# Block pooling of an attention and convolution block on eight Trainium2 cores: 28 accumulating matmuls of the transposed image with indicator matrices in place of vector additions, and the first loads in another order

## The chip, the cores and the metric

One Trainium2 chip (trn2), all eight cores. The image batch has two images; four cores share one image, and each computes one quarter of its output. The cores don't talk to each other. The metric is the device time of the slowest core in microseconds (us), lower is better.

## The reference

Two images of 128 channels and 56x56 pixels. What is computed, cut to its steps:

```
x    = x + depthwise3x3(x, pos_w) + pos_b
feat = x as [pixels, 128];  Q = feat
blk  = mean of feat over each 8x8 block           # 49 blocks, 128 channels
scores = lin(gelu(lin(blk, s1)), s2);  idx = top_4(scores)
y_cmp = attention(Q, blk, blk)                    # 8 heads of 16
y_sel = attention(Q, blk[idx], blk[idx])
y_win = attention(Q, 7x7 window around each pixel)
g     = softmax(lin(layernorm(Q), g_w))           # 3 gates per pixel
y     = g0*y_cmp + g1*y_sel + g2*y_win + Q
t     = depthwise3x3(lin(y, pin_w));  x1, x2 = halves of t
out   = layernorm(y + lin(gelu(x1) * x2, pout_w))
```

All arithmetic that matters here is float32. The change touches only how `blk` is computed. The mean over a block of x after the 3x3 convolution is a weighted sum of nine block sums of the raw x, each over the block shifted by (dy, dx), with zeros outside the image; the weights are the nine taps of the channel.

## The kernel before

Everything is written out by hand: each engine has its own instruction stream, and semaphores order them. A core holds its quarter with its halo (XQ, 33x33 pixels) and, since the block means need the whole image, the whole image too (XF, 128 channels by 3,136 pixels). The program has a first stage, in which features, keys, queries and block means are made, and a long window stage, in which a table of step numbers (`jobs_at`, lines 313 to 347) fixes for every job the step and the PSUM bank.

Loads. SyncE (SP) issues, in this order, the vectors (vec), the constants (cst, 267 columns: identity, head masks and others), the first weights (W, 384 columns), the other weights, the rows and eight mask DMAs, of which the last two wait for GpSimd's memsets (`slack`, line 379). ScalarE issues XQ and then XF on its own queue (lines 837, 838).

The features. VectorE computes the convolution for the left 18 columns of the features from XQ as two scalings, 16 fused multiply-adds and two edge copies (lines 1027 to 1039, semaphore `feat_left`).
Keys and queries. The quarter is worked in four bands of rows (three of 8, one of 5). `project(t)` (line 585) makes a band's queries and keys on TensorE; `first_part`, `residual`, `second_part` and `third_part` on ScalarE, VectorE, ScalarE and GpSimd split them into three bf16 parts, and SyncE's `place(t)` (line 387) moves the parts to the rows of Q and K with 12 DMAs per band. `project(t)` waits for the residuals of band t - 2, whose banks it takes. project(0) stands between the sixth and the seventh of the nine taps on TensorE, behind a small matmul for the gate weights (line 608), which reads the centring matrix `cenw` = identity - 1/128 that GpSimd makes (line 433). `values(t, bank)` (line 594) makes the window values of two bands.

Pooling. GpSimd adds halves of the 8-pixel runs of XF (line 448, 1,568 outputs per partition), VectorE adds further to sums over 8 columns and their shifted versions (lines 1053 to 1061), then over 8 rows and their shifted versions (lines 1065 to 1071), multiplies by the nine taps (1072), adds them (1073), and scales (1074, `blk_ready`). The four residuals of VectorE stand between these steps; residual(2) and residual(3) come behind line 1074. In all, pooling is 14 operations on VectorE and one on GpSimd.

Behind `blk_ready`. TensorE's first job is "block" (line 700), which also waits for all the masks, `slack` and the other weights. ScalarE then applies the GELU of the scores (890) and does second_part(2) and second_part(3), VectorE ranks the scores, picks four blocks and makes their keys and values in small steps (`choose`, lines 1092 to 1125); `masked` (line 1080) writes the block keys with the head masks (line 1087). SyncE issues place(0) and place(1), then waits for `blk_ready` and loads the taps of the second convolution into XF's memory (line 408, 1,152 KB, broadcast to all partitions), since XF is free then. GpSimd makes the convolution's weights from them in eight operations (lines 487 to 503) once its third parts and one copy are done. The dense window stage starts with line 807, one warm-up matmul in step 0; from there TensorE works through 32 steps of window attention with the other jobs between them, and at the end the convolution (line 757) and the last norm.

Of the kernel before, what the change touches and what calls it, by code (L numbers as in the profile page):

```python
# [15 lines left out]
C = 128  # L16
# [113 lines left out]
NC32 = CSUM + C  # L130

def shape_constants():
# [38 lines left out]
def build(nc, xq, xf, wts, vecs, rows, dwr, c32, cmask, out):  # L172
    ctx = ExitStack()
    with ctx:
# [18 lines left out]
        epsc = sb("epsc", [128, 1])  # L193
        identb = sb("identb", [128, 128], BF16)
# [18 lines left out]
        S4 = WTB[:, 9 * C:9 * C + PIX // 2].rearrange("p (r b c) -> p r b c", b=NBS, c=BLOCK // 2)  # L213
# [6 lines left out]
        XF = sb("XF", [128, PIX])  # L220
# [143 lines left out]
        def _(sp):  # L364
            sp.dma_start(vec[:], vecs).then_inc(sem("vec_loaded"), 16)
            sp.dma_start(cst[:], c32).then_inc(sem("cst_loaded"), 16)
            sp.dma_start(W[:, 0:WFIRST], wts[:, 0:WFIRST]).then_inc(sem("wqkv_loaded"), 16)
            sp.dma_start(W[:, WFIRST:], wts[:, WFIRST:]).then_inc(sem("w_loaded"), 16)
# [38 lines left out]
            sp.wait_ge(sem("blk_ready"), 1)  # L407
# [14 lines left out]
        def _(pool):  # L422
# [3 lines left out]
            g.memset(meanw[:], 1.0 / C).then_inc(sem("consts"), 1)  # L426
            g.memset(epsc[:], EPS).then_inc(sem("consts"), 1)
# [53 lines left out]
            def weights(step):  # L481
                pin2 = bc(w("pin", HID, HID).unsqueeze(1), [128, 3, HID])
                half2 = bc(halfpin[:].unsqueeze(1), [128, 3, HID])
                if step == 0:
                    pool.wait_ge(sem("taps_loaded"), 16)
                    pool.wait_ge(sem("w_loaded"), 16 * 2)
                    ins = g.tensor_scalar(halfpin[:], w("pin", HID, HID), 0.5, None, ALU.mult)
# [88 lines left out]
        def _(pe):  # L576
# [791 lines left out]
```

## Time and profile before

| | us |
|---|---|
| median of 3 runs | 162.66 |
| lowest and highest of them | 161.56, 163.55 |
| profiled execution: span of its slowest core (core 6) | 161.9 |
| profiled execution: shortest span of a core (core 7) | 152.0 |
| profiled execution: its own time beside the span | not given |
| TensorE busy, share of the span | 77% |
| VectorE, ScalarE, GpSimd busy | 70%, 39%, 43% |

The span runs from a core's first to its last instruction; the time is taken from outside and holds the span of the slowest core. Busy shares are means over the whole span. The rows that follow show single stretches; PE is TensorE, PEld its weight loads, DVE VectorE, ACT ScalarE, POOL GpSimd, and SPq the issuing of DMAs by SyncE. L and a number is a line of the kernel.

### The profile page before, as it was taken

The page shows a single profiled execution, that of the slowest core. Times are in us where ns is not written, and L with a number is a line of the kernel's source. Part 1 is how long each engine was busy: PE and PEld are TensorE (multiplying, and loading weights), DVE is VectorE, ACT ScalarE, POOL GpSimd, SP SyncE. Part 2 cuts the span into 40 slices and gives each one's busy share as a digit, 9 for nine tenths or more (in the row PEclk, how much of TensorE's full clock was granted, in tenths as well). Part 3 has the DMA queues.
Part 4 walks back from the last instruction along what each step waited for, and adds up shares of the span by engine and source line. Part 5 has one row for each costly group of instructions (what it writes and reads, how often), then busy time and mean ns, then how long its engine had stood idle before and what let it go on. Part 6 is the DMA issues. An engine that isn't in the chain of part 4 may idle for free.

```text
span 161.9 us, 2728 instructions; the slowest of 8 cores (152.0 to 161.9 us)
## 1 busy us (share of the span) xinstructions
PE 124.3 (77%) x948; PEld 87.0 (54%) x948; DVE 113.1 (70%) x254; ACT 63.7 (39%) x146; POOL 68.8 (43%) x111
## 2 busy tenths in 40 slices
PE   6309977277368509999799998899999996799850
PEld 2004534246247306665565666577778895696630
DVE  0199039998986986965992789632499997997023
ACT  3025157244601001456446642473563364120381
POOL 2029964030869960000890214023244986873100
PEclk9965999655555556999999999999999999655996
DMA  4999998657606400014200000000000000000002
GB/s 97 240 288 272 178 166 145 153 148 128 261 18 155 104 0 0 4 36 102 68 4 1 1 4 2 0 5 0 4 0 0 0 4 0 0 2 0 0 0 99
DMA packets 10746, 10.89 MB, mean 67 GB/s; under 512 B 5486, under 2 KB 10222, under 8 KB 10350
## 3 DMA queue, kind: packets, MB, share of 16 engines
q1 hardware_dynamic: 10446, 8.57, 22.7%
q10 hardware_dynamic: 288, 2.16, 4.8%
q8 instruction: 7, 0.11, 0.3%
q14 instruction: 5, 0.04, 0.1%
HBM read 6.16 MB, written 0.40 MB: 41 GB/s over the span
## 4 chain that ended last, share of the span: by engine, by line
PE 47%; DVE 22%; POOL 13%; DMA 6%; issue 5%; ACT 4%; SPq 0%; POOLq 0%; DVEq 0%; ACTq 0%
PE banks L757 13%; DMA cst<-in_c 6%; PE banks L830 4%; PE banks L794 4%; PE banks L813 3%; PE banks L730 3%; POOL cgw L433 3%; PE banks L777 3%; DVE wn L1216 3%; DVE KM L1087 3%; POOL XQ L465 2%; POOL WT L448 2%; PE banks L785 2%; PE banks L791 2%; PE banks L750 2%
## 5 line engine op out<-in xcount | busy, mean ns | idle before, releaser
L927 ACT ACTIVATE P<-banks 126x480 f32<-126x480 f32 (+5 forms) x32 | 14.5, 452 | 31.7 <-PE banks L813 31.7
L1188 DVE SCALAR_TENSOR_TENSOR AC<-T,vec,AC 128x224 f32<-128x224 f32 (+7 forms) x48 | 26.5, 620 | 0.0
L757 PE MATMUL banks<-D,WT 128*128 128x196 f32 (+2 forms) x144 | 24.2, 333 | 1.1 <-POOL D L534 1.0
L757 PEld LDWEIGHTS banks<-D,WT 128*128 128x128 f32 x144 | 22.7, 226 | 2.4 <-issue 1.6
L478 POOL TENSOR_TENSOR Pn<-Ex,rg 121x392 f32<-121x392 f32 (+1 forms) x14 | 7.3, 541 | 35.8 <-DVE rg L1159 35.8
L777 PE MATMUL banks<-K,Q 126*64 126x196 bf16 (+2 forms) x128 | 9.3, 287 | 9.6 <-DVE G L1233 6.1
L1216 DVE TENSOR_REDUCE wn<-banks 128x4 f32<-128x784 f32 (+2 forms) x16 | 13.6, 884 | 3.2 <-PE banks L777 3.1
L615 PE MATMUL banks<-XQ,WT 128*128 128x448 f32 (+1 forms) x18 | 9.2, 664 | 6.5 <-ACT WT L844 6.5
L777 PEld LDWEIGHTS banks<-K,Q 126*64 126x64 bf16 x128 | 6.2, 130 | 12.7 <-issue 9.3
L452 POOL TENSOR_TENSOR pk<-pr,pk 128x722 bf16<-128x722 f32 (+1 forms) x4 | 5.8, 1469 | 14.7 <-ACT pk L855 14.7
L830 PE MATMUL banks<-P,Vw 126*17 126x120 f32 (+5 forms) x256 | 10.7, 243 | 0.0
L615 PEld LDWEIGHTS banks<-XQ,WT 128*128 128x128 f32 x18 | 4.2, 242 | 11.5 <-issue 10.7
L813 PE MATMUL banks<-Q,K 128*128 128x120 bf16 (+5 forms) x128 | 10.3, 202 | 0.0
L813 PEld LDWEIGHTS banks<-Q,K 128*128 128x128 bf16 x128 | 8.0, 98 | 4.3 <-issue 2.1
L969 ACT ACTIVATE mb<-banks 128x392 f32<-128x392 f32 (+2 forms) x12 | 4.6, 384 | 10.5 <-PE banks L757 10.5
L1142 DVE TENSOR_REDUCE mx<-banks 121x8 f32<-121x392 f32 (+1 forms) x14 | 4.6, 372 | 5.7 <-PE banks L730 5.5
L942 ACT ACTIVATE gsq<-banks 121x384 f32<-121x384 f32 (+1 forms) x3 | 1.3, 419 | 15.9 <-PE banks L741 8.6
L794 PE MATMUL banks<-PT,VP 106*128 106x242 f32 (+1 forms) x32 | 6.8, 356 | 0.3 <-issue 0.3
L591 PE MATMUL banks<-FP,W 128*128 128x232 f32 (+1 forms) x8 | 2.8, 434 | 5.3 <-DVE pr L1048 4.3
L730 PE MATMUL banks<-Af,FQ 128*121 128x424 f32 x14 | 6.8, 568 | 0.0
L1035 DVE SCALAR_TENSOR_TENSOR FP<-XQ,vec,FP 128x224 f32<-128x224 f32 (+5 forms) x16 | 6.8, 497 | 0.0
L433 POOL TENSOR_TENSOR cgw<-cst,meanw 128x128 f32<-128x128 f32 x1 | 4.4, 4402 | 5.4 <-DMA cst<-in_c 5.4
(221 smaller groups left out, 278.0 us busy)
## 6 DMA issues: line engine op xcount, KB each, us to landing
K<-pk SPq DMA_DIRECT2D x18, 122.5 KB, 2.4
XF<-in_xf ACTq DMA_DIRECT2D x1, 1568.0 KB, 12.7
XF<-in_dwr SPq DMA_DIRECT2D x1, 1152.0 KB, 8.0
W<-in_wts SPq DMA_DIRECT2D x1, 1056.0 KB
Q<-pk SPq DMA_DIRECT2D x18, 58.0 KB, 2.1
K<-in_cmask SPq DMA_DIRECT2D x3, 245.0 KB, 14.4
K<-pk SPq DMA_DIRECT2D x6, 96.2 KB, 2.3
XQ<-in_xq ACTq DMA_DIRECT2D x1, 544.5 KB, 7.0
```

The costliest lines, as they stand in the source:

```text
L433: g.tensor_tensor(cenw, ident, meanw[:], ALU.subtract).then_inc(sem("cenw"), 1)
L478: g.tensor_tensor(dst, src, by, ALU.mult).then_inc(sem("c_norm"), 1)
L615: last = mm(dst[:, lo:, :], diag[:, t, :], XQ[:, lo + dy:FS + dy, LEFT + dx:FS + dx], start=(n == 0), stop=(n == 8), skip_group_check=True)
L730: last = mm(bank(b0, QT, SC), FQ[:, QT * n:QT * (n + 1)], Af[:], start=False, stop=True, skip_group_check=True)
L757: last = mm(bank(b0, C, zn, zn * at0), WT[:, dy, part, C * grp:C * (grp + 1)], D[h][:, part, dy:dy + OUT, :].rearrange("p r c -> p (r c)") ...
L777: last = mm(PS[MQ * e:MQ * (e + 1), b0 + p // 2, p % 2 * keys:(p % 2 + 1) * keys], Q[t][0:SHIFT0, q0:q0 + MQ], K[t][0:SHIFT0, first:first ...
L794: last = mm(bank(b0, C, QT * GROUPS[n][1]), VP[:, j, :], PT[n][:, j, :], start=(j == 0), stop=(j == PAIRS - 1))
L813: last = mm(PS[:, SCORE_BANKS[q % 2], g * n:(g + 1) * n], K[t][:, first:first + 128], Q[t][:, q0:q0 + n], start=True, stop=True)
L830: last = mm(PS[QUAD * g:QUAD * g + VH, PRODUCT_BANK, at0:at0 + n], Vw[t][0:BROWS[b] * KR[t], b, 4 * u + g, :], P[p % 4][0:BROWS[b] * KR[t] ...
L927: a(P[q % 4][0:keys, 0:n], bank(SCORE_BANKS[q % 2], keys, n), ACT.Exp, scale=SCALE).then_inc(sem("w_exp"), 1)
L1188: ve.scalar_tensor_tensor(out=o, in0=src, scalar=v(V_DW + 9 * grp + SIDE_TAPS[k]), in1=o, op0=ALU.mult, op1=ALU.add).then_inc(sem(f"conv{g ...
L1216: ve.tensor_reduce(wn[t % 2][:, :, c].rearrange("p (b j) -> p b j", j=2), src, AX.X, ALU.max, negate=True).then_inc(free, 1)
```

## The change

The block sums come from TensorE. The host passes the whole image transposed: 28 chunks, each of two image rows (112 pixels on the partitions) by 128 channels. A constant matrix in cst, whose entries are 0 and 1, says for each of the 112 pixels to which of the shifted blocks it belongs. 28 matmuls, with the chunk as the stationary operand and 63 or 84 columns of that matrix as the moving one, accumulate all 441 sums (49 blocks by nine shifts) per channel in one PSUM bank. Every block row has four chunks; the first and the last of them also add to the block row above or below. VectorE then multiplies the 441 sums, read from PSUM, by the taps, adds and scales. TensorE does the 28 matmuls in three groups, of 10, 10 and 8, between project(1), project(2), project(3) and the two `values`.

With it: cst is loaded in two parts, 139 columns first, the rest (128 columns for the window sums and 231 for the indicators) behind the first weights; the image is loaded by SyncE, in two DMAs, ahead of the other weights, and no longer by ScalarE; project(0) and the gate product stand behind all nine taps; cenw is one ScalarE activation (identity with a bias of -1/128) behind the diagonals; the DMA of the taps waits for the pooled sums and not for `blk_ready`; residual(2) comes ahead of the weighting on VectorE; a wait for the gate weights' bank moves ahead of the first chunk. The diff, with the changes of constants and of memory that only follow from this cut short:

```diff
+POOLK = 2 * SIDE
+CHUNKS = PIX // POOLK
+EACH = CHUNKS // NBS
+DXB = 3 * NBS
+POOLN = (4 * DXB, 3 * DXB, 3 * DXB, 4 * DXB)
+POOLC = (0, 4 * DXB, 4 * DXB, 7 * DXB)
+CPOOL = CSUM + C
+NC32 = CPOOL + 11 * DXB
...
-            sp.dma_start(cst[:], c32).then_inc(sem("cst_loaded"), 16)
+            sp.dma_start(cst[:, 0:CSUM], c32[:, 0:CSUM]).then_inc(sem("cst_loaded"), 16)
             sp.dma_start(W[:, 0:WFIRST], wts[:, 0:WFIRST]).then_inc(sem("wqkv_loaded"), 16)
+            sp.dma_start(cst[:, CSUM:], c32[:, CSUM:]).then_inc(sem("w_loaded"), 16)
+            sp.dma_start(XF[0:POOLK, :], xf[:, 0:(CHUNKS - EACH) * C]).then_inc(sem("xf_loaded"), 16)
+            sp.dma_start(XG[0:POOLK, :], xf[:, (CHUNKS - EACH) * C:]).then_inc(sem("xg_loaded"), 16)
             sp.dma_start(W[:, WFIRST:], wts[:, WFIRST:]).then_inc(sem("w_loaded"), 16)
...
-            sp.wait_ge(sem("blk_ready"), 1)
+            sp.wait_ge(sem("pooled"), 1)
             sp.dma_start(XF[:, 0:9 * HID], bc(dwr, [128, 9 * HID])).then_inc(sem("taps_loaded"), 16)
...
+            g.memset(negc[:], -1.0 / C).then_inc(sem("consts"), 1)
...
-            pool.wait_ge(sem("cst_loaded"), 16)
-            pool.wait_ge(sem("consts"), 2)
-            g.tensor_tensor(cenw, ident, meanw[:], ALU.subtract).then_inc(sem("cenw"), 1)
...
-            pool.wait_ge(sem("xf_loaded"), 16)
-            x4 = XF[:].rearrange("p (r b c) -> p r b c", b=NBS, c=BLOCK)
-            g.tensor_tensor(S4, x4[:, :, :, 0:4], x4[:, :, :, 4:8], ALU.add).then_inc(sem("s_steps"), 1)
...
             for n, t in enumerate([4] + SIDE_TAPS):
-                if n == 6:
-                    pe.wait_ge(sem("cenw"), 1)
-                    pe.wait_ge(sem("gate_rows"), 1)
-                    mm(bank(EARLY_BANK, C, 3), cenw, gw[:], start=True, stop=True).then_inc(sem("gate_w"), 1)
-                    pe.wait_ge(sem("wqkv_loaded"), 16)
-                    pe.wait_ge(sem("feat_left"), 1)
-                    project(0)
...
+            def pool_chunks(lo, hi):
+                for n in range(lo, hi):
+                    y, j = divmod(n, EACH)
+                    at0, c0, width = 9 * NBS * y, POOLC[j], POOLN[j]
+                    if j == 0 and y:
+                        at0 -= DXB
+                    elif j == 0:
+                        c0, width = c0 + DXB, width - DXB
+                    if j == EACH - 1 and y == NBS - 1:
+                        width -= DXB
+                    source, at = (XF, n) if y < NBS - 1 else (XG, j)
+                    last = mm(bank(EARLY_BANK, C, width, at0), source[0:POOLK, C * at:C * (at + 1)], cst[0:POOLK, CPOOL + c0:CPOOL + c0 + width],
+                              start=(n == 0), stop=(n == CHUNKS - 1), skip_group_check=True)
+                return last
+
+            pe.wait_ge(sem("cenw"), 1)
+            pe.wait_ge(sem("gate_rows"), 1)
+            mm(bank(EARLY_BANK, C, 3), cenw, gw[:], start=True, stop=True).then_inc(sem("gate_w"), 1)
+            pe.wait_ge(sem("wqkv_loaded"), 16)
             pe.wait_ge(sem("feat_left"), 2)
+            project(0)
             pe.wait_ge(sem("feat_right"), 2)
             project(1)
+            pe.wait_ge(sem("w_loaded"), 16 * 3)
+            pe.wait_ge(sem("xf_loaded"), 16)
+            pe.wait_ge(sem("gate_w_read"), 1)
+            pool_chunks(0, 10)
             project(2)
             values(0, VALUE_BANKS[0]).then_inc(sem("vals"), 1)
+            pool_chunks(10, 20)
             project(3)
             values(1, VALUE_BANKS[1]).then_inc(sem("vals"), 1)
-            pe.wait_ge(sem("w_loaded"), 16 * 2)
+            pe.wait_ge(sem("xg_loaded"), 16)
+            pool_chunks(20, CHUNKS).then_inc(sem("pooled"), 1)
...
             act.dma_start(XQ, xq).then_inc(sem("xq_loaded"), 16)
-            act.dma_start(XF[:], xf).then_inc(sem("xf_loaded"), 16)
...
+            act.wait_ge(sem("consts"), 3)
+            a(cenw, ident, ACT.Identity, bias=negc[:]).then_inc(sem("cenw"), 1)
             a(identb[:], ident, ACT.Copy).then_inc(sem("identb"), 1)
...
-            dve.wait_ge(sem("s_steps"), 1)
-            link(ve.tensor_tensor(S4[:, :, :, 0:2], S4[:, :, :, 0:2], S4[:, :, :, 2:4], ALU.add))
             residual(0)
...
             residual(1)
...
-            link(ve.tensor_tensor(VSw[:], VS[:].rearrange("p d k n -> p (d k) n"), bc(c1[:, 0:9].unsqueeze(2), [128, 9, NBLK]), ALU.mult))
-            link(ve.tensor_reduce(blk[:], VSw[:].rearrange("p t n -> p n t"), AX.X, ALU.add))
+            residual(2)
+            dve.wait_ge(sem("pooled"), 1)
+            sums = bank(EARLY_BANK, C, 9 * NBLK).rearrange("p (y t b) -> p y b t", y=NBS, t=9)
+            by = bc(c1[:, 0:9].unsqueeze(1).unsqueeze(1), [128, NBS, NBS, 9])
+            link(ve.tensor_tensor(VSw[:].rearrange("p (y b) t -> p y b t", y=NBS), sums, by, ALU.mult))
+            link(ve.tensor_reduce(blk[:], VSw[:], AX.X, ALU.add))
             ve.tensor_scalar(blk[:], blk[:], 1.0 / BLOCK ** 2, v(V_POSB), ALU.mult, ALU.add).then_inc(sem("blk_ready"), 1)
-            residual(2)
             residual(3)
```

## Rows read from the trace of the kernel before

**Rows 1.** The page, core 6: clock and bytes in 40 slices of 4.05 us
```profile
PEclk9965999655555556999999999999999999655996
...
GB/s 97 240 288 272 178 166 145 153 148 128 261 18 155 104 0 0 4 36 102 68 4 1 1 4 2 0 5 0 4 0 0 0 4 0 0 2 0 0 0 99
```

**Rows 2.** Spans and mean granted clocks of the cores
```profile
core 0: 157.6 us, clock 0.853
...
core 6: 161.9 us, clock 0.834
```

**Rows 3.** Chain that ended last, core 6: start us, us, what
```profile
1.19 10.00 DMA cst<-in_c
11.27 4.40 POOL cgw L433
...
19.46 3.48 POOL WT L448
```

**Rows 4.** Timeline, core 6, 0 to 24 us: start, us, engine, line, count
```profile
7.87 0.77 DVE L1028 TENSOR_SCALAR FP<-XQ,c,vec 128x352 f32<-128x352 f32 x2 [1.91 <-DMA XQ<-in_xq]
...
11.82 6.72 PE L615 MATMUL banks<-XQ,WT 128*128 128x448 f32 x12 [6.48 <-ACT WT L844]
...
15.83 0.20 DVE L1039 COPY FP<-FP 128x63 f32<-128x63 f32 x1
...
18.52 0.64 PE L591 MATMUL banks<-FP,W 128*128 128x232 f32 x2
...
19.87 2.43 PE L615 MATMUL banks<-XQ,WT 128*128 128x448 f32 x6
...
20.77 0.69 SPq L392 DMA_DIRECT2D Q<-pk  x1
...
22.34 0.65 ACT L874 ACTIVATE FP<-banks,vec 128x448 f32<-128x448 f32 x1 [1.60 <-PE banks L615]
...
23.31 0.63 PE L591 MATMUL banks<-FP,W 128*128 128x232 f32 x2 [1.01 <-ACT FP L875]
```

**Rows 5.** Timeline, core 6, 24 to 38 us
```profile
26.50 1.04 PE L598 MATMUL banks<-W,FB 128*126 128x128 f32 x8
...
34.58 1.26 SPq L392 DMA_DIRECT2D Q<-pk  x2
34.76 0.62 DVE L1072 TENSOR_TENSOR VSw<-VS,c 128x441 f32<-128x441 f32 x1
...
36.39 0.25 DVE L1074 TENSOR_SCALAR blk<-blk,vec 128x49 f32<-128x49 f32 x1
...
37.83 0.60 SPq L408 DMA_DIRECT2D XF<-in_dwr  x1
```

**Rows 6.** Timeline, core 6, 42 to 65 us
```profile
45.86 0.86 POOL L487 TENSOR_SCALAR halfpin<-W 128x256 f32<-128x256 f32 x1 [1.53 <-DMA XF<-in_dwr]
...
55.88 3.55 POOL L503 TENSOR_TENSOR WT<-WT,halfpin 128x768 f32<-128x768 f32 x2
55.98 3.49 DVE L1087 TENSOR_TENSOR VM<-kv,cst 128x16 f32<-128x16 f32 x2
59.39 0.15 DVE L1233 COPY G<-banks 121x9 f32<-121x9 f32 x1
...
64.40 0.39 PE L807 MATMUL banks<-warm 128*128 128x512 bf16 x1
```

**Rows 7.** Core 0, lines 1074 and 807: durations ns, first and last start
```profile
L1074 DVE TENSOR_SCALAR blk<-blk,vec x1: 251/251/251, 34.7 to 34.7; 128x49 f32<-128x49 f32 x1
...
L807 PE MATMUL banks<-warm x1: 471/471/471, 59.8 to 59.8; 128*128 128x512 bf16 x1
```

**Rows 8.** DMA issues, core 6: out<-in, count, KB, us to landing
```profile
XF<-in_xf ACTq DMA_DIRECT2D x1, 1568.0 KB, 12.7
```

**Rows 9.** Core 6, line 757: timeline, then chain that ended last
```profile
139.13 7.95 PE L757 MATMUL banks<-D,WT 128*128 128x84 f32 x36 [1.04 <-POOL D L534]
...
151.64 1.30 PE banks L757 x12
```

More of the change, by code:

```diff
@@ L142, in shape_constants @@
         c[QUAD * (m // QUAD) + DH, CSUM + m] = 1
+    row, col = np.arange(POOLK) // SIDE, np.arange(POOLK) % SIDE
+    for j in (0, 1, EACH - 1):
+        first = -1 if j == 0 else 0
+        for n in range(POOLN[j] // NBS):
+            dy, dx = divmod(n + 3 * first, 3)
+            r, x = row + 2 * j - BLOCK * (dy // 3) - (dy % 3 - 1), dx - 1
+            for b in range(NBS):
+                inside = (r >= 0) & (r < BLOCK) & (col - x >= BLOCK * b) & (col - x < BLOCK * (b + 1))
+                c[0:POOLK, CPOOL + POOLC[j] + NBS * n + b] = inside
     parts = []
@@ L193, in build @@
         epsc = sb("epsc", [128, 1])
+        negc = sb("negc", [128, 1])
         identb = sb("identb", [128, 128], BF16)
@@ L638, in _ @@
                         pe.wait_ge(sem("blk_ready"), 1)
-                        pe.wait_ge(sem("gate_w_read"), 1)
                     elif first_banks:
@@ L1049, in residual @@
                                             op0=ALU.add, op1=ALU.subtract).then_inc(sem("residual"), 1)
-            dve.wait_ge(sem("s_steps"), 1)
-            link(ve.tensor_tensor(S4[:, :, :, 0:2], S4[:, :, :, 0:2], S4[:, :, :, 2:4], ALU.add))
             residual(0)
-            link(ve.tensor_tensor(S[:, 1, :, :], S4[:, :, :, 0], S4[:, :, :, 1], ALU.add))
-            x4 = XF[:].rearrange("p (r b c) -> p r b c", b=NBS, c=BLOCK)
-            ve.tensor_tensor(S[:, 0, :, :], S[:, 1, :, :], x4[:, :, :, BLOCK - 1], ALU.subtract)
@@ L1059, in _ @@
-            link(ve.tensor_tensor(S[:, 2, :, :], S[:, 1, :, :], x4[:, :, :, 0], ALU.subtract))
-            ve.tensor_tensor(S[:, 0, :, 1:], S[:, 0, :, 1:], x4[:, :, 0:NBS - 1, BLOCK - 1], ALU.add)
-            link(ve.tensor_tensor(S[:, 2, :, 0:NBS - 1], S[:, 2, :, 0:NBS - 1], x4[:, :, 1:, 0], ALU.add))
-            residual(1)
-            s4 = S[:].rearrange("p k (y r) b -> p (k y) r b", r=BLOCK)
-            vs = VS[:].rearrange("p d k (y b) -> p d (k y) b", b=NBS)
-            link(ve.tensor_reduce(vs[:, 1, :, :], s4.rearrange("p n r b -> p n b r"), AX.X, ALU.add))
@@ L1066, in _ @@
-            ve.tensor_tensor(vs[:, 0, :, :], vs[:, 1, :, :], s4[:, :, BLOCK - 1, :], ALU.subtract)
-            link(ve.tensor_tensor(vs[:, 2, :, :], vs[:, 1, :, :], s4[:, :, 0, :], ALU.subtract))
-            s5 = S[:].rearrange("p k (y r) b -> p k y r b", r=BLOCK)
-            v5 = VS[:].rearrange("p d k (y b) -> p d k y b", b=NBS)
-            ve.tensor_tensor(v5[:, 0, :, 1:, :], v5[:, 0, :, 1:, :], s5[:, :, 0:NBS - 1, BLOCK - 1, :], ALU.add)
-            link(ve.tensor_tensor(v5[:, 2, :, 0:NBS - 1, :], v5[:, 2, :, 0:NBS - 1, :], s5[:, :, 1:, 0, :], ALU.add))
@@ L1347 @@
         in_maps.append({
-            "xq": a["x"][m][:, sr, sc][:, 0:XS, 0:XS], "xf": a["x"][m].reshape(C, PIX), "wts": wts, "vecs": vc, "rows": rows,
+            "xq": a["x"][m][:, sr, sc][:, 0:XS, 0:XS], "xf": a["x"][m].reshape(C, CHUNKS, POOLK).transpose(2, 1, 0).reshape(POOLK, CHUNKS * C), "wts": wts, "vecs": vc, "rows": rows,
             "dwr": dwc[:, HID:].reshape(1, 9 * HID), "c32": c32, "cmask": cmask})
```

11 lines of the change are left out of this document (4 added, 7 removed).

## The prediction

> **What bounds the kernel now.** Read the page first, then the spans by core, the chain that ended last, and the timeline of the stretch that the change touches. The page shows TensorE's granted clock at full level (2.4 GHz) from 16 to 28 us and at half (1.2 GHz) from about 31 to 61 us, and DMA bytes running high until 16 us [rows 1]. Core 6 is the slowest, with 161.9 us; core 0 needs 157.6 us [rows 2].
>
> Core 6's chain starts with the constants: cst lands at 11.19 us, and GpSimd's cgw and then the first pooling addition (line 448, ending at 22.9 us) follow [rows 3]. The timeline shows what else hangs on that landing. XQ lands at 7.87 us, and VectorE builds the left features until 16.03 us. TensorE can start the nine taps of the right features only at 11.82 us; project(0) starts at 18.52 us between the sixth and the seventh tap, the last three taps end at 22.3 us, ScalarE writes the right features, and project(1) starts at 23.31 us [rows 4]. VectorE meanwhile works off the pooling, and blk_ready comes at 36.64 us (36.39 + 0.25) [rows 5].
>
> Behind blk_ready stands a serial stretch of small steps (score, rank, chosen blocks, keys) up to TensorE's line 807, the start of the dense window stage, at 64.40 us: 27.8 us. Its last part runs beside GpSimd's eight tap-weight operations, from 45.86 us (when the taps' DMA lands) to 59.43 us. There two tiny VectorE additions (line 1087, 16 elements) take 3.49 us and end with GpSimd's last one (55.88 + 3.55); the next VectorE instruction starts at 59.39 us [rows 6]. Where this goes better, as on core 0, blk_ready at 34.95 us and line 807 at 59.8 us stand 24.85 us apart [rows 7]. From line 807 to the end core 6 takes 161.9 - 64.4 = 97.5 us and core 0 takes 157.6 - 59.8 = 97.8 us. So the time is the start of line 807 on the latest core, plus 97.5 us; nothing in the change touches what is behind that point. I count on core 6.
>
> **The change part by part.** Let T be the start of project(0) on TensorE, 18.52 us now [rows 4].
>
> *The early loads.* XF, 1,568 KB, now goes out on ScalarE's queue right behind XQ and lands 12.7 us after its issue [rows 8], so it is under way in just the time in which cst (133 KB) waits on the other queue. Afterwards XF stands behind cst's first part (139 of 267 columns) and the first weights in SyncE's own queue, and only XQ is ahead of or beside cst. Bounds for the landing of cst: at best with XQ, 7.9 us, at worst as now, 11.19 us. I take 8.0, since all bytes ahead of it are then XQ, vec and 71 KB. A rule weighs against this. The Trainium skill, DMA: Bandwidth & Descriptors, section Issuing engines are not separate DMA queues, says that DMAs run on the same 16 engines whichever engine issues them, and that several issuers only save issue time. By it, taking XF off ScalarE's queue would move nothing, and cst would land at 11.2 us as before; that is the first rival's case. Here the order changes too, and that is why I don't follow it.
>
> The taps: 18 passes, which cost 2.43 / 6 = 0.40 us each at full clock and 6.72 / 12 = 0.56 us in the mixed stretch [rows 4]: 7.3 to 10.1 us. From 8.5 us (landing plus the first diagonal) they end at 15.8 to 18.6 us. The gate product, moved behind them, costs 0.5 us at most. cenw is now one ScalarE activation of diagonal size behind the nine diagonals, long done by then; GpSimd loses the 4.4 us of cgw and the 3.5 us of line 448, which frees nothing that is late. project(0) also needs the left features at 16.03 us. So T is 16.1 to 19.1 us; I take 16.9.
>
> *From T to the pooled sums, on TensorE.* ScalarE's first part ends 2.25 us after T (SyncE's first place starts then, 20.77 us), and its two right-feature writes until project(1) take 0.97 us (22.34 to 23.31) [rows 4]; T + 3.2 us. What TensorE does then: project(1) and project(2) at 1.35 us each (18.52 to 19.87), project(3), with 530 columns against 722, at 1.0 us [rows 4], and two times values at 1.04 us [rows 5]: 5.8 us. The steps that they wait for (residual 0 and 1, band_keys 0 and 1) no longer queue behind pooling on VectorE and are done in time.
>
> Added: 28 float32 matmuls, 56 passes, each with a fresh 128-column weight load and 63 or 84 moving columns. The same shape exists: line 757 with 84 columns takes 1.30 / 12 = 0.108 us per pass at full clock and 7.95 / 36 = 0.221 us at half [rows 9]. The longer passes of values take 0.13 us [rows 5]. 56 passes cost 6.0 us (0.108) to 7.3 us (0.13) at full clock, and 12.4 us at half. TensorE was at full clock from 16 to 28 us before [rows 1] and gets more work there now: I take 6.3 us. cst's second part, XF and the remaining weights must have landed by T + 4.6 = 21.5 us. All loads ahead are 3.7 MB; the page's slices add up to 0.39 + 0.97 + 1.17 + 1.10 = 3.63 MB by 16.2 us [rows 1], so about 16.5 us, with 5 us of cover. If the rate with one queue were only 170 GB/s, as after 16 us, the last would land at 7.9 + 2.4/0.17 = 22 us and cost 0.5 us.
>
> *VectorE.* Eleven of its 14 pooling operations go; weighting, sum and scale stay, 34.76 to 36.64 us = 1.9 us [rows 5], plus 0.2 us for the semaphore. The weighting reads PSUM now; I leave its price between 0.6 and 0.9 us inside the 1.9. So blk_ready = T + 3.2 + 5.8 + 6.3 + 0.2 + 1.9 = T + 17.4 = 34.3 us, 2.3 us earlier than 36.64. Break-even: with T = 16.9, pooling on TensorE may cost 8.6 us.
>
> *SyncE's queue.* The taps' DMA is issued when place(0) and place(1) have gone out (24 DMAs at 1.26 / 2 = 0.63 us [rows 5]), not at blk_ready. It went at 37.83 us [rows 5]; now it goes at T + 2.25 + 15.1 + 0.3 = T + 17.7 = 34.6 us, and the new wait for the pooled sums (T + 15.5) is over by then. It lands 8.0 us later as before (37.83 to 45.86) [rows 5, 6], at 42.6 us. GpSimd's operations last 13.6 us and end at 56.2 us.
>
> *Line 807.* Bounds: blk_ready + 24.85 = 59.2 us (core 0's distance), blk_ready + 27.8 = 62.1 us (core 6's). Since VectorE was held to GpSimd's end, its 5.0 us from there (59.43 to 64.40) give 61.2 us as a ceiling of its own. I take 60.9 us, 3.5 us earlier. The rest, 97.5 us, stays.
>
> The sum: 161.9 - 3.5 = 158.4 us of span. The profiled execution's own time isn't given beside its span; the median of the runs shown, 162.66 us, is 0.8 us above the span. 158.4 + 0.8 = 159.2 us.
>
> **The rivals.**
>
> *The constants come no earlier.* If cst still lands at 11.2 us, the taps end at 11.82 + 6.72 + 2.43 = 21.0 us, T is 21.4, blk_ready 38.8, and the taps' DMA is issued at 39.1 us. GpSimd ends at 60.7 us and line 807 starts at 63.7 to 65.7 us: 162.0 to 164.0 us, no change that can be told. For it: bytes ahead are bytes ahead, whatever the queue. Against it: XF moves over 100 GB/s while cst waits.
>
> *Slower: pooling at half clock.* One mechanism: the 56 passes are bound by weight loads and cost 12.4 us if the granted clock is 1.2 GHz there, as it was from about 31 us on [rows 1]. blk_ready becomes T + 23.5 = 40.4 us, line 807 about 67 us, the time 166 us. It decides where pooling exceeds 8.6 us, a mean of 0.154 us per pass. Against it: TensorE's gaps before 28 us get shorter, not longer.
>
> *Faster than forecast: good phases.* If the taps run at full clock throughout, T is 16.1 and blk_ready 33.5 us; if VectorE also slips between GpSimd's operations as on core 0, line 807 starts at 58.4 us, and the time is 156.7 us. Against it: the time is that of the latest of eight cores, and one of them will catch GpSimd badly.
>
> **How the numbers follow.** The forecast's case (blk_ready 1.3 to 3.5 us earlier, time 158.0 to 160.9) gets 0.56, half of it beyond 2%; good phases (155.5 to 158.0) 0.20; constants no earlier, or gains lost to small waits (160.9 to 164) 0.18; slower by the half clock 0.06. Two per cent, about what a measurement of this kernel can tell from no change, is 3.25 us, that is 159.4 us; the forecast lies just beyond it. Faster by over 2%: 0.28 + 0.20 = 0.48; within: 0.28 + 0.18 = 0.46; slower: 0.06. The range leaves out the best of the good phases and the worst of the other two: 156.7 to 162.3 us.
>
> **What would show each step.** Right: the first of line 615's taps starts near 8.5 us, project(0) near 17; 56 passes with 63 to 84 columns take 6 to 7 us in three groups at clock 1.0; blk_ready near 34.3 on core 6; the taps' DMA issued near 34.6; line 807 near 61, and 97.5 us from there. Wrong: cst at 11 us; passes of 0.2 us; TensorE waiting for XF or the weights ahead of the first chunk; line 1087 held for longer than before, so that blk_ready is early and line 807 isn't; or the cores' latest one having got no earlier start.

## The result: slower, by its latest cores

The changed kernel takes 165.63 us (median of 4 runs, 164.92 to 166.14) where the kernel before took 163.11 us beside it (4 runs): ratio 1.0223, 95% interval 1.0139 to 1.0306. So it is slower; that it is so by more than 2% isn't shown. Some executions of every kernel here run with the cores of a part of the chip at a lower granted clock and take longer, and the ratios and intervals leave these out, while the medians hold them. Forecast were 159.2 us and a range of 156.7 to 162.3. The profiled execution took 164.92 us with a span of 163.1. First the spans by core:

```profile
core 0: 155.7 us, clock 0.884
core 1: 151.1 us, clock 0.910
core 2: 163.1 us, clock 0.837
core 3: 157.1 us, clock 0.875
core 4: 161.3 us, clock 0.855
core 5: 159.7 us, clock 0.874
core 6: 155.5 us, clock 0.885
core 7: 150.0 us, clock 0.910
```

Five of the eight cores are below their span in the trace of the kernel before, and core 6, on which the forecast was worked out, went from 161.9 [rows 2] to 155.5 us. But cores 2 and 4, formerly 159.2 and 154.3 us, now take 163.1 and 161.3. The time is the latest core's, so a change that helps most cores is slower. Which cores are late varies: in the other three executions the slowest were cores 1, 3 and 5.

Core 6 is what was predicted. Its rows for the pooling passes (duration min/median/max in ns, first and last start) and for line 839, the former line 807:

```profile
L637 PE MATMUL banks<-cst,XF x48: 221/275/293, 20.1 to 29.3; 112*128 112x63 f32 x26, 112*128 112x84 f32 x22
...
L839 PE MATMUL banks<-warm x1: 607/607/607, 57.6 to 57.6; 128*128 128x512 bf16 x1
```

A matmul's duration there includes its place in TensorE's pipeline; the cost of a pass is read from the timeline, where twenty of them take 2.34 us. Against the kernel before [rows 4, 5, 7]: the first tap starts at 7.3 us, not 11.82; blk's last operation at 31.8, not 36.39; line 839 at 57.6, not 64.40. On core 2, the slowest, line 839 starts 7.9 us later than on core 6 (of its matmul only the weight load is on record):

```profile
L839 PEld LDWEIGHTS banks<-warm x1: 95/95/95, 65.5 to 65.5; 128*128 128x128 bf16 x1
```

Core 2, the slowest, from 5 to 24 us (timeline: start, us, engine, line, count, idle before):

```profile
5.16 3.92 DVE L1061 TENSOR_SCALAR FP<-XQ,c,vec 128x352 f32<-128x352 f32 x2
...
5.57 6.98 PE L622 MATMUL banks<-XQ,WT 128*128 128x448 f32 x18 [0.83 <-ACT WT L875]
...
8.38 0.56 POOL L460 MEMSET Vw<- 126x544 f32 x1
...
8.99 6.79 DVE L1068 SCALAR_TENSOR_TENSOR FP<-XQ,vec,FP 128x310 f32<-128x310 f32 x16
...
16.35 0.63 PE L605 MATMUL banks<-FP,W 128*128 128x232 f32 x2 [3.68 <-DVE FP L1072]
...
19.38 1.14 PE L605 MATMUL banks<-FP,W 128*128 128x232 f32 x2 [1.48 <-ACT FP L908]
```

Three things are to be seen here. VectorE's two scalings, 0.77 us in the kernel before [rows 4], take 3.92 us and end just after GpSimd's last memset (8.38 + 0.56). The second of them takes 3,537 ns of it. TensorE's 18 tap passes, now started at 5.57 us, are over at 12.5 us at full clock. So TensorE idles 3.68 us ahead of project(0), and 1.48 us ahead of project(1), whose first two passes then take 1.14 us against project(0)'s 0.63: half clock (1.2 GHz). The page's clock line, in slices of 4.08 us, and the next rows of the timeline:

```profile
PEclk9999655696555555999999999999999999755997
```
```profile
21.94 4.37 PE L637 MATMUL banks<-cst,XF 112*128 112x63 f32 x20
...
28.62 1.91 PE L612 MATMUL banks<-W,FB 128*126 128x128 f32 x8
...
35.71 1.04 PE L637 MATMUL banks<-cst,XG 112*128 112x84 f32 x8
36.78 0.36 SPq L427 DMA_DIRECT2D XF<-in_dwr  x1
...
38.09 0.25 DVE L1093 TENSOR_SCALAR blk<-blk,vec 128x49 f32<-128x49 f32 x1
...
55.98 3.57 POOL L517 TENSOR_TENSOR WT<-WT,halfpin 128x768 f32<-128x768 f32 x2
56.08 3.50 DVE L1105 TENSOR_TENSOR KM<-kv,cst 128x16 f32<-128x16 f32 x2
```

The first twenty passes take 4.37 us (0.22 each, the half-clock price of [rows 9]), the first values 1.91 us against 1.04 [rows 5]. blk comes 21.7 us after project(0) on this core, 16.0 us after it on core 6.

### The profile page after: what moved, and what is told of

Same layout as the page of the kernel before. It is cut to its first block, busy times and chain, and to the rows that moved or that the text cites. A ratio compares the mean times of both kernels' runs of the same rounds, so it can differ in the third digit from the quotient of the medians.

```text
span 163.1 us, 2826 instructions; the slowest of 8 cores (150.0 to 163.1 us)
## 1 busy us (share of the span) xinstructions
PE 131.9 (81%) x1003; PEld 96.0 (59%) x1004; DVE 105.8 (65%) x243; ACT 64.3 (39%) x147; POOL 60.7 (37%) x110
## 4 chain that ended last, share of the span: by engine, by line
PE 59%; DVE 21%; POOL 6%; ACT 5%; issue 4%; DMA 2%; POOLq 0%; DVEq 0%; ACTq 0%
PE banks L789 13%; PE banks L637 5%; PE banks L862 4%; DVE FP L1068 4%; PE banks L826 4%; PE banks L845 3%; PE banks L606 3%; PE banks L612 3%; PE banks L809 3%; PE banks L762 3%; DVE wn L1234 3%; DVE KM L1105 3%; POOL XQ L479 2%; DVE FP L1061 2%; DMA vec<-in_vecs 2%
## 5 line engine op out<-in xcount | busy, mean ns | idle before, releaser
L960 ACT ACTIVATE P<-banks 126x480 f32<-126x480 f32 (+5 forms) x32 | 14.5, 453 | 32.0 <-PE banks L845 31.8
L492 POOL TENSOR_TENSOR Pn<-Ex,rg 121x392 f32<-121x392 f32 (+1 forms) x14 | 7.3, 544 | 36.8 <-DVE rg L1177 36.8
L1081 DVE SCALAR_TENSOR_TENSOR pr<-banks,vec,pk 128x232 f32<-128x232 f32 (+3 forms) x8 | 4.5, 567 | 10.5 <-ACT pk L884 10.5
L884 ACT ACTIVATE pk<-banks,vec 128x232 bf16<-128x232 f32 (+3 forms) x8 | 4.3, 543 | 13.4 <-PE banks L605 10.3
L637 PEld LDWEIGHTS banks<-cst,XF 112*128 112x128 f32 x48 | 8.4, 267 | 1.0 <-issue 1.0
L637 PE MATMUL banks<-cst,XF 112*128 112x63 f32 (+1 forms) x48 | 8.2, 346 | 0.0
L622 PE MATMUL banks<-XQ,WT 128*128 128x448 f32 (+1 forms) x18 | 7.0, 540 | 0.8 <-ACT WT L875 0.8
L605 PE MATMUL banks<-FP,W 128*128 128x232 f32 (+1 forms) x8 | 3.3, 509 | 5.2 <-DVE FP L1072 3.7
```

Of the source, the lines that this page charges most:

```text
L492: g.tensor_tensor(dst, src, by, ALU.mult).then_inc(sem("c_norm"), 1)
L622: last = mm(dst[:, lo:, :], diag[:, t, :], XQ[:, lo + dy:FS + dy, LEFT + dx:FS + dx], start=(n == 0), stop=(n == 8), skip_group_check=True)
L637: last = mm(bank(EARLY_BANK, C, width, at0), source[0:POOLK, C * at:C * (at + 1)], cst[0:POOLK, CPOOL + c0:CPOOL + c0 + width], start=(n = ...
L960: a(P[q % 4][0:keys, 0:n], bank(SCORE_BANKS[q % 2], keys, n), ACT.Exp, scale=SCALE).then_inc(sem("w_exp"), 1)
```

## The experiments

All are small edits, timed beside the kernel before, whose median lay between 163.3 and 163.8 us in every group of runs.

**a1: GpSimd's memsets behind VectorE's scalings.**
```
+            pool.wait_ge(sem("pos0"), 1)
+            pool.wait_ge(sem("pos1"), 1)
             g.tensor_copy(n1rep[:], bc(v(V_N1B), [128, QT]))...
```

> The changed kernel, but GpSimd waits for VectorE's first two feature operations (line 1061) before its copies and memsets. Theory (VectorE's first feature operations are held by GpSimd's memsets, which the earlier constants let start at 5 us; so project(0) comes up to 3.9 us behind the last tap, TensorE idles, its clock falls to half and pooling costs double on that core): line 1061 takes 0.77 us on every core again and not 1.6 to 3.9, the left features are ready 0.8 to 3.1 us earlier, the gap ahead of project(0) stays under 1.5 us, all pooling passes run at full clock, no core has blk_ready after 34 us, and the time is about 159 us, 4 faster than before. Rival (the clock falls because of the pooling's own load, whatever is ahead of it): one or two cores still pool at half clock and the time stays at 164 to 166 us.

161.93 us, ratio 0.9894 (0.9845 to 0.9942). The scalings take 0.39 and 0.46 us on every core (core 2's first row below), no core has blk after 34 us, and in the profiled execution no core pooled at half clock. The hold and what hangs on it is so shown. It cost 3.7 us by the two medians, and 5.4 us by the two ratios (1.0223 and 0.9894 of 163.3 us). The forecast of about 159 us for this run missed: it is only 1.4 us below the kernel before. VectorE's tap operations (line 1070, two SBUF inputs) run beside the memsets unstretched, fifteen of them in 6.47 us, 0.43 us each:

```profile
6.94 0.77 DVE L1063 TENSOR_SCALAR FP<-XQ,c,vec 128x352 f32<-128x352 f32 x2
7.62 6.47 DVE L1070 SCALAR_TENSOR_TENSOR FP<-XQ,vec,FP 128x310 f32<-128x310 f32 x15
...
9.02 0.10 POOL L456 MEMSET FQ<- 128x6 f32 x1
...
11.79 0.56 POOL L462 MEMSET Vw<- 126x544 f32 x1
```

The Trainium skill, SBUF — State Buffer, section SBUF: two separate sides, says that VectorE and GpSimd share a port pair that one of them holds alone for an instruction: VectorE needs it in its two-port modes, and with two SBUF inputs only against a GpSimd operation that reads SBUF. That memsets hold a scaling and not a tap operation agrees with it. By that text a hold would last one memset, 0.56 us at most; on core 2 of the changed kernel it outlasted a whole train of memsets, 3.5 us, and the measurement decides. It isn't always so: on core 0 the scaling was through after 1.15 us (at 6.98 us), with the memsets running on until 9.33. What tells the two cases apart no run shows.

**a2: fillers ahead of project(0), memsets left as they are.**
```
+            for n in range(8):
+                mm(bank(PRODUCT_BANK), warm[:, 0:C], warm[:], start=True, stop=True)
             pe.wait_ge(sem("wqkv_loaded"), 16)
             pe.wait_ge(sem("feat_left"), 2)
             project(0)
```

> The changed kernel with eight bf16 warm-up matmuls (128x512, about 1.7 us) on TensorE between the gate product and project(0); the features are as late as in the changed kernel. Theory (idle TensorE ahead of project(0) lets the clock fall): the longest idle stretch shrinks from 3.9 to about 2 us, no core pools at half clock, and although cores with a short gap get project(0) up to 1.7 us later, the slowest core gains: 160 to 162 us. Rival (late features themselves cost the time, not the clock): the slowest core stays at 163 us of span, 165 us.

162.80 us, ratio 0.9896 (0.9810 to 0.9982), which can't be told from a1. Both expectations missed: cores 1, 5 and 7 still pooled at half clock, and the time lies above 160 to 162 us and below 165. Core 5 did so with no gap ahead of project(0) at all; its idle time stood elsewhere:

```profile
13.26 1.89 PE L645 MATMUL banks<-warm 128*128 128x512 bf16 x8
14.99 0.56 PE L605 MATMUL banks<-FP,W 128*128 128x232 f32 x2
...
17.89 0.66 PE L605 MATMUL banks<-FP,W 128*128 128x232 f32 x2 [1.48 <-ACT FP L910]
...
21.75 4.53 PE L637 MATMUL banks<-cst,XF 112*128 112x63 f32 x20 [2.33 <-DMA row<-in_rows]
```

TensorE waits 2.33 us for row. The first passes need only XF and the constants' second part, but the change hung those constants on the semaphore of the remaining weights and rows. I had looked at the gap ahead of project(0) alone; the gap ahead of the passes can bring the fall too.

**a4: project(0) back between the sixth and seventh tap.** The gate product and project(0) stand where the kernel before has them; all else is as changed.
```
+                if n == 6:
+                    pe.wait_ge(sem("cenw"), 1)
+                    pe.wait_ge(sem("gate_rows"), 1)
+                    mm(bank(EARLY_BANK, C, 3), cenw, gw[:], start=True, stop=True).then_inc(sem("gate_w"), 1)
+                    pe.wait_ge(sem("wqkv_loaded"), 16)
+                    pe.wait_ge(sem("feat_left"), 1)
+                    project(0)
                 pe.wait_ge(sem("diag"), n + 1)
```

> The changed kernel with the gate product and project(0) back between the sixth and the seventh tap. Theory: six taps end 2 us earlier than nine did and TensorE then waits for the left features as long as 6 us on cores where the constants land early, so more cores fall to half clock than the two of eight seen: 165 to 168 us. Rival (moving project(0) behind the taps is what costs): 160 to 162 us.

163.72 us (161.78 to 165.34, 5 runs), which can't be told from the kernel before. Both expectations missed. TensorE did wait for the left features, up to 5.55 us, but every core pooled at full clock: on five of the eight cores the fall came earlier, on project(0) and the three taps behind it. On core 0 these six passes take 3.15 us, and 2.43 in [rows 4]:

```profile
18.28 3.15 PE L629 MATMUL banks<-XQ,WT 128*128 128x448 f32 x6
```

By the time of the passes TensorE had been busy again. They start at 22.4 to 26.1 us and blk comes at 34.1 to 37.7, so what the passes gain is spent on the later start.

**b1: the kernel before with the early loads alone.** XF goes out on SyncE behind the first weights.
```
+            sp.dma_start(XF[:], xf).then_inc(sem("xf_loaded"), 16)
             sp.dma_start(W[:, WFIRST:], ...)
...
-            act.dma_start(XF[:], xf).then_inc(sem("xf_loaded"), 16)
```

> The kernel before with one part of the change alone: the whole image is loaded on SyncE's queue behind the first weights, not on ScalarE's queue behind XQ; constants in one piece, pooling on VectorE and GpSimd as before. Theory: the constants land at 5 to 8 us instead of 9 to 12, and the early constants alone buy nothing, since the left features bound project(0): GpSimd's centring matrix and memsets now run into VectorE's first feature operations, and TensorE stands idle between the sixth tap and project(0): 162 to 166 us. Rival (the early constants are the gain of the change and pooling on TensorE its loss): 159 to 161 us.

160.51 us, ratio 0.9828 (0.9756 to 0.9901): 2.8 us faster than before, where I had expected nothing. The reordered loads are a gain, and what the change does beside them then made the kernel slower. The scalings take 0.39 and 0.46 us here on seven cores (0.56 on the eighth), though the constants are as early: GpSimd still waits for cst and makes cgw ahead of its memsets. So what let the memsets run into the scalings is that this wait was taken from GpSimd, not the early constants by themselves. The hold shows once more, now from GpSimd's first pooling addition, on core 0 and, a copy earlier, on core 1:

```profile
12.51 3.50 POOL L449 TENSOR_TENSOR WT<-XF 128x1568 f32<-128x1568 f32 x1 [1.28 <-DMA XF<-in_xf]
12.70 3.36 DVE L1039 COPY FP<-FP 128x63 f32<-128x63 f32 x1
```
```profile
L1037 DVE COPY FP<-FP x1: 3515/3515/3515, 14.6 to 14.6; 128x96 f32<-128x96 f32 x1
```

A copy of 63 elements takes 3.36 us (0.20 in [rows 4]). On seven of the eight cores one of the two edge copies is held for 3.4 to 3.5 us. The eighth, core 4, has the shortest span, 148.8 us against 155.4 to 158.0.

**b2: b1 with that addition behind the left features** (`pool.wait_ge(sem("feat_left"), 1)` ahead of it).

> The kernel of b1 (pooling by additions, constants loaded first) with GpSimd's first pooling addition held back until VectorE has made the left features. Theory (on b1's core 0 this addition stretched VectorE's last left-feature copy to 3.4 us, as GpSimd's memsets stretched the scalings in the changed kernel): that copy takes 0.1 to 0.3 us on every core; the addition of 3.5 us then ends at 16 to 22 us, VectorE's sums a little later on the early cores: 159.5 to 161, at most 1 us below b1. Rival (the slowest core of b1 is one whose copies weren't held): 160.5 as b1, or up to 1 us above it, since the sums are later.

159.92 us, ratio 0.9766 (0.9676 to 0.9856). Both copies take 0.20 to 0.21 us on every core. By the two ratios the kernel is 1.0 us below b1 (0.0062 of 163 us), which lies inside the intervals; what the hold cost b1 is therefore small and not shown.

**c1: a1 with a semaphore of its own for the indicator matrices.**
```
-            sp.dma_start(cst[:, CSUM:], c32[:, CSUM:]).then_inc(sem("w_loaded"), 16)
+            sp.dma_start(cst[:, CSUM:], c32[:, CSUM:]).then_inc(sem("sums_loaded"), 16)
...
-            pe.wait_ge(sem("w_loaded"), 16 * 3)
+            pe.wait_ge(sem("sums_loaded"), 16)
```

> The kernel of a1 with the indicator matrices on a semaphore of their own, so that the first pooling passes no longer wait for the rest of the weights and the rows. Theory (idle stretches of TensorE around project(0), project(1) and the first passes, added together, take the clock down, and what takes it down on some cores of a1's longer runs is this wait for the last loads): no core starts its first pass more than 0.2 us after project(1)'s last pass, last passes end by 30 us on every core, the span of the slowest core 155 to 157.5, the time 158.5 to 160.5 and at least 1 us below a1's 161.9. Rival (the last loads are hidden on every core that sets the time, and the slow cores of a1 lose their time elsewhere): 161 to 162.5, like a1.

161.09 us, ratio 0.9857 (0.9778 to 0.9935). From a1 this can't be told, as the rival had it. The passes follow project(1) on all cores, blk comes at 29.4 to 33.8 us, and yet the slowest core has a span of 159.3, not 155 to 157.5: this expectation missed. The idle time doesn't sort the cores neatly either: behind gaps of 0.53 and 1.48 us core 4 ran project(1) and the first passes at half clock, behind gaps of 0.54 and 1.48 us core 0 did not. The sums were 3.0 us earlier in the mean of the cores (31.8 us, against 34.8 in the kernel before), but the slowest core had them at 33.8 us, and from there to line 842 it needed 28.0 us, where core 1 needed 26.1 and core 0 25.6. The loss had to be sought behind the sums.

**c2 and c3: the gap made, and the same gap filled.** c2 is a1 with eight fillings of VSw on VectorE ahead of the last left-feature copies; c3 is c2 with fourteen warm-up matmuls between gate product and project(0).
```
+            for n in range(8):
+                link(ve.memset(VSw[:], 0.0))
             dve.wait_ge(sem("pos0"), 9)
```

> The kernel of a1 with eight fillings of a small tile on VectorE (some 0.4 to 0.5 us each) ahead of the left features' last copies, so that TensorE stands idle for 3 us or more ahead of project(0) on every core. Theory (idle time ahead of project(0) makes the clock fall during it and the pooling): all or nearly all 8 cores show half clock in the passes (0.22 us each, groups of twenty of 4.4 us), weighting 21.5 us or more after the start of project(0) where a1 has 16.1, the whole 169 to 173 us. Rival (the fall belongs to something else, such as the loads or the cores' places): the passes stay at 0.11 us on at least six cores, weighting 16 us after project(0), the whole 164 to 166.

> c2 with fourteen 512-column warm-up matmuls of TensorE (0.22 us each, some 3.2 us) between the gate product and project(0), so that the same delay holds no idle time. Theory: passes at 0.11 us on at least six cores, weighting 16 us after project(0), the whole 4 to 6 us below c2. Rival (the delay, not the idle time, brings the fall): like c2 within 1.5 us.

c2 took 169.05 us (two executions), c3 165.87 (three, 162.69 to 165.99). Core 7 of c2, then of c3, with project(0) at 20.4 and 20.6 us:

```profile
20.40 1.11 PE L607 MATMUL banks<-FP,W 128*128 128x232 f32 x2 [2.74 <-DVE FP L1076]
...
27.19 4.37 PE L639 MATMUL banks<-cst,XF 112*128 112x63 f32 x20
```
```profile
17.62 3.18 PE L647 MATMUL banks<-warm 128*128 128x512 bf16 x14
...
24.92 2.34 PE L639 MATMUL banks<-cst,XF 112*128 112x63 f32 x20
```

blk's last operation follows project(0) by 21.5 us in the one and by 16.0 in the other. Over the cores it is 18.5 to 22.9 us in c2 (all eight fell, four of them only for the first part of the passes) and 16.0 on seven cores of c3, 17.6 on the eighth, which still had gaps of 2.20 and 1.48 us. So the idle time takes the clock, not the delay. In time c3 stays 3.2 us below c2, less than the 4 to 6 expected; with so few executions, which spread by as much, this size is rough.

**d1, d2, d3: GpSimd's tap weights behind VectorE's masked products.** What c1 left is seen on its slowest core, core 3. Its line 1108 (masked keys and values), durations in ns:

```profile
L1108 DVE TENSOR_TENSOR VM<-kv,cst x4: 174/269/364, 37.0 to 56.6; 128x196 f32<-128x196 f32 x2, 128x16 f32<-128x16 f32 x2
L1108 DVE TENSOR_TENSOR KM<-kv,cst x4: 1723/1786/1906, 43.7 to 52.8; 128x196 f32<-128x196 f32 x2, 128x16 f32<-128x16 f32 x2
```

The same operation takes 174 ns beside an idle GpSimd and 1,723 ns beside the tap-weight operations of 1.80 us. On that core the masked operations between 43.7 and 56.4 us lose 8.7 us (3.79 against 0.76, 1.23 and 1.83 against 0.23 each, 3.49 against 0.39: 3.0 + 1.0 + 1.6 + 3.1). The edit, in c1 (d1), in b2 (d2) and in the kernel before alone (d3):
```
+                    pool.wait_ge(sem("vm_ready"), 2)
                     pool.wait_ge(sem("taps_loaded"), 16)
```

> The kernel of c1 with GpSimd's preparation of the depthwise taps (13.5 us of SBUF work) held back until VectorE has finished its small masked keys and values. Theory (while GpSimd works on SBUF, VectorE's operations that read and write SBUF alone are held to GpSimd's pace: on c1's slowest core a 128x16 product took 1.7 us where 0.19 is its undisturbed time, 8.7 us in all between 43 and 57 us, and this gives back what earlier sums had won): each masked product takes 0.2 to 0.4 us on every core, VectorE is done with them at 45 to 49 us, the window stage starts 4 to 7 us earlier on the slowest core, GpSimd ends the taps' preparation at 60 to 63 us, before its next work is due; the time 154 to 158. Rival (the stage is bound by TensorE's logits and gates, and the held products hide beside them): 160 to 161.5, like c1.

> The same wait added to b2 (pooling by additions, constants loaded first, first addition held back). Theory: 153.5 to 157.5, within 1.5 us of d1, since pooling by matmuls and by additions gives the sums at the same time (30 to 34 us) and nothing else differs. If pooling on TensorE is worth something by itself once the other waits are gone, d1 is more than 1.5 us below this kernel; if it costs something, as c1 against b2 (161.1 against 159.9) lets one think, d1 stays above it.

> The kernel before with that wait and nothing else. Theory (VectorE is held in the kernel before as well: on its core 6 the products between 46 and 59.5 us took 3.49, 2.25, 1.87 and 1.83 us in groups of two or one): the masked products take 0.2 to 0.4 us each, the window stage starts 3 to 5 us earlier, 157.5 to 160.5. Rival (bound by TensorE's logits in this stage): 162 to 164.

d1 took 156.88 us (155.03, 156.1, 157.65 and 171.2), d2 157.24 (155.46 to 158.62), d3 161.11; d3 has ratio 0.9773 (0.9665 to 0.9880), and lies just above its expected 157.5 to 160.5. On d1's core 0, with project(0) at 17.5 us about as late as c1's core 3 (17.8):

```profile
48.16 0.39 DVE L1109 TENSOR_TENSOR KM<-kv,cst 128x16 f32<-128x16 f32 x2
...
48.72 0.39 DVE L1109 TENSOR_TENSOR VM<-kv,cst 128x16 f32<-128x16 f32 x2
49.20 0.86 POOL L504 TENSOR_SCALAR halfpin<-W 128x256 f32<-128x256 f32 x1 [7.83 <-DVE VM L1109]
...
59.83 1.64 DVE L1296 TENSOR_TENSOR G<-G,gst 121x21 f32<-121x21 f32 x1
```

The masked products are done at 49.1 us, where c1's core 3 needs until 56.7, and line 843 follows at 53.5 (its weight load), not at 61.8. GpSimd ends at 63.2. New holds appear further on (line 1296, 1.64 us for 21 columns). Not all that is won at line 843 is kept: from there to the end d1's cores take 95.4 to 101.6 us, c1's 93.1 to 97.8.

**e1 and e2: pooling by matmuls and by additions, each with its waits mended.** e1 is the kernel of d1, e2 that of d2, with more executions of each. Between them stands not only the pooling but all that the change brings beside the early loads: project(0) behind all nine taps, cgw on ScalarE, the constants in two parts, the earlier DMA of the taps and residual(2) ahead of the weighting.

> The kernel of d1 once more in more rounds, beside e2 on one chip, to tell whether pooling by matmuls is itself worth anything when nothing else holds the sums back. Theory (it is worth nothing measurable: sums ready at 29 to 34 us in both, and the stage after them is the same): 155 to 158, within 1 us of e2. Rival (it gains by itself: VectorE's 7 us of additions gone): at least 1.5 us below e2.

> The kernel of d2 once more, as the other side of e1. Theory: 155.5 to 158.5. If the half clock that c1 and the changed kernel risk in the pooling stretch counts over many executions, this kernel is below e1 by 0.5 us or more.

e1 155.72 us, ratio 0.9500 (0.9390 to 0.9611); e2 158.73 us, ratio 0.9742 (0.9654 to 0.9829). The two intervals don't overlap, and the medians are 3.0 us apart (the ratios 4.0). Between d1 and d2, the same two kernels with four executions each, it was 0.4 us; over all executions the medians are 156.1 us (11) and 158.5 (10). So my theory fell, and the change with what comes with it is worth some 2.4 us, a size that is less sure than its sign. The rival's reason, VectorE's time, isn't borne out: blk comes at 29.2 to 33.8 us in e1 and at 30.1 to 32.9 in e2. On core 4 blk is even 3.1 us later in e1 (33.2 against 30.1), and so is the window stage's first line, by 1.7 us; yet the span is 149.1 us against 154.4. First e1, then e2:

```profile
L843 PE MATMUL banks<-warm x1: 390/390/390, 53.3 to 53.3; 128*128 128x512 bf16 x1
```
```profile
L810 PE MATMUL banks<-warm x1: 607/607/607, 51.6 to 51.6; 128*128 128x512 bf16 x1
```

Core 4 of each, in stretches (us, then PE, PEld, DVE, ACT, POOL busy, granted clock, DMA share, GB/s):

```profile
22.00:28.00 6.00, 6.00 (x49) 5.49 (x48) 1.92 (x3) 3.98 (x8) 2.80 (x2) 1.00 1.19 185
...
52.00:60.00 8.00, 6.15 (x55) 4.17 (x55) 7.79 (x10) 2.15 (x6) 7.84 (x5) 0.84 0.02 5
60.00:150.00 90.00, 77.90 (x745) 56.79 (x745) 66.27 (x160) 42.61 (x101) 38.16 (x67) 0.97 0.06 15
```
```profile
22.00:28.00 6.00, 2.78 (x10) 2.16 (x11) 5.90 (x8) 2.70 (x6) 2.22 (x2) 0.80 1.17 191
...
52.00:60.00 8.00, 5.07 (x42) 3.51 (x40) 7.38 (x11) 1.48 (x5) 6.74 (x4) 0.71 0.01 2
60.00:150.00 90.00, 82.80 (x747) 61.40 (x743) 61.30 (x152) 41.35 (x98) 35.60 (x65) 0.93 0.04 11
```

The passes keep TensorE busy from 22 to 28 us (6.00 of 6 against 2.78), and its clock is full there (1.00 against 0.80). From 52 us on e1 again has more of the full clock (0.84 against 0.71), and from 60 us its TensorE needs 77.90 us where e2's needs 82.80 for nearly the same instructions (745 and 747 on record).

Much of that last difference stands near the end, and it is no matter of this pair alone. The same two cores from 135 to 140 us, e1 first, and then cores 7 and 6 of the changed kernel:

```profile
135.00:140.00 5.00, 4.41 (x24) 2.94 (x23) 5.00 (x14) 0.81 (x2) 2.81 (x7) 1.00 0.00 0
```
```profile
135.00:140.00 5.00, 5.00 (x26) 5.00 (x25) 5.00 (x14) 1.18 (x4) 3.28 (x6) 0.50 0.01 2
```
```profile
135.00:140.00 5.00, 4.41 (x24) 2.94 (x24) 5.00 (x14) 1.00 (x3) 3.62 (x8) 1.00 0.00 2
```
```profile
135.00:140.00 5.00, 5.00 (x24) 5.00 (x24) 5.00 (x14) 1.06 (x5) 3.14 (x6) 0.50 0.01 2
```

In this stretch some cores fall to half clock and others don't. In the changed kernel those that don't (cores 1 and 7) take 93.0 and 93.3 us from line 839 to the end, the others 97.2 to 97.8: 4 to 5 us. In e1 two cores fall there and in e2 four, and the slowest cores of both are among them. What brings this late fall, and whether the pooling passes have any part in it, no run separates.

## Why the prediction was wrong, step by step

- *Constants land early.* Held: the first tap starts at 5.5 to 8.0 us (8.5 forecast), and b1 shows the step by itself, 2.8 us. The first rival has lost: cst's first part lands at 4.8 to 7.4 us, not at 11.2, and the 1,568 KB that moved from beside the constants to behind them were worth 2.8 us of the whole. The rival was drawn from the Trainium skill, DMA: Bandwidth & Descriptors, section Issuing engines are not separate DMA queues. That section's sentence isn't refuted by it, since b1 changed the order of the loads too and not only the engine that issues them.
- *"GpSimd loses the 4.4 us of cgw and the 3.5 us of line 448, which frees nothing that is late."* Failed, and this is the first cause. In the kernel before GpSimd waited for cst until 11.2 us, so its memsets ran behind VectorE's scalings. Freed, they start at 5.4 to 8.0 us and hold the second scaling: it takes 3.4 to 3.5 us on cores 2, 3 and 4 and 1.15 us on the others, where 0.39 is its undisturbed time. The term stood at nothing in the sum; its price is a1's gain, 3.7 us by the medians.
- *T = 16.9 (16.1 to 19.1).* 14.1 to 17.8 on the eight cores, so the size holds; but on cores 2, 3, 4 and 7 the left features set it and not the taps, and TensorE idles until they come.
- *56 passes at 6.3 us, full clock; "TensorE's gaps before 28 us get shorter, not longer."* Right on six cores (from T to the start of blk's last operation 16.0 us, 17.6 on core 7; the working had 17.4 to its end), wrong on the two that decide. The taps end earlier than they used to and no longer stand behind project(0), the features come later: ahead of project(1) there was one gap of 1.01 us [rows 4], and now there are 3.68 and 1.48 us. The half-clock rival, which I gave 0.06, is what happened, and c2 and c3 show its mechanism. That its 166 us meet the measured 165.6 is in part luck. It had all 56 passes at half clock, 12.4 us, and blk_ready at 40.4; on core 2 only the first twenty and a part of the next were, the passes took 8.7 us in all, and blk was ready at 38.3, the rest of the loss lying in project(1), project(2) and the gaps. Line 839 came at 65.5, not 67, and its own terms, 67 + 97.5 + 0.8, add up to 165.3. The trace of before had shown the sequence: TensorE idles 6.48 us ahead of 11.82 [rows 4], and in the slices from 8 to 16 us its clock is 0.6 and 0.5 [rows 1].
- *The taps' DMA at 34.6, GpSimd's end at 56.2, line 807 at 60.9.* On core 6: 34.8, 55.7 and 57.6. On core 2: 36.8, 59.6 (VectorE held until then) and 65.5. The working treated this hold as a fixed distance behind blk. It is a loss of its own, up to 8.7 us, and early sums only shift it: c1 won 2.6 us over the kernel before, d1 with the hold gone 6.9.
- *97.5 us behind line 807.* 97.9 us on core 6 of the changed kernel, 97.6 on core 2. It is no constant, though: it was read from cores 0 and 6, and cores 4 and 7 of the same trace take 93.3 and 93.1 us. The difference goes with the late fall of the clock shown under e1 and e2, and the working didn't ask for it. On the cores that set the time it held.
- *Execution time 0.8 us above the span.* In the runs with both numbers it is 1.7 to 2.3 us (164.92 against 163.1). The sum was made from the profiled execution but its offset from other runs' median, which makes the forecast 1 us too low.

The choice of core 6 was an error of method: the slowest core of before was not the slowest of after. The sum should have been made for the core on which GpSimd's and VectorE's first work falls together worst. Which core that is couldn't be read from the trace of before (scalings starting at 5.0, 5.2 and 6.7 us were held for 3.4 us or more, others at 5.3 and 5.5 for 1.15), but that there would be one could.

## What to carry to other kernels

When an edit frees an engine from an early wait, list what it does next and whose operations a trace shows stretched beside it: a wait can be what keeps two engines apart. Where the metric is the latest core, work the sum out for the core on which the new overlap is worst, not for the one that is slowest now. And look at small VectorE operations whose duration is that of GpSimd's neighbour (a 128x16 product in 1.7 us): one wait for GpSimd there was worth more (161.1 us in c1 to 156.9 in d1 and 155.7 in e1, with the pooling on TensorE kept) than the change that was planned, and only behind it did the change itself pay.

## What the hardware showed that I had not expected

A train of eighteen GpSimd memsets, each 0.1 to 0.56 us, kept one VectorE tensor_scalar waiting through all of it on core 2 (3,537 ns against 394), and on core 0 only through its first third (1,147 ns), while scalar_tensor_tensor ran beside such a train at 0.43 us. GpSimd's 3.5 us addition held a 63-element copy for 3.36 us. Half clock from 130 to 145 us, near the kernel's end, comes on some cores and not on others and goes with 4 to 5 us of a core's span. And a kernel with more matmuls, in a stretch in which TensorE had idled, was some 2.4 us faster than one that made the same sums on other engines, with the sums ready at about the same time.
